# Adjacency layer with residual and norm on eight cores: the last block's first 24 steps joined to the second group

## The diff under test

The steps are cut into four stretches in place of three. The first group is as it was. Then four blocks, the second group's three and the last block, go through steps 0 to 23 together, in chunks of 4 steps by 512 columns. Then the second group goes alone through steps 24 to 63 in nine chunks of four steps and two of two, and the last block through steps 24 to 63 in the same cut. What the joint stretch gathered for the last block (sums of x and of the degree) is folded, multiplied by the weights and added into `last_ps`. `xw` is made for steps 24 to 63 only, in five parts, and the extra product by the identity that began `last_ps` is gone.

```diff
-GROUPS = (4, 3, 1)
-STEPS = ((4,) * 16, (4,) * 16, (2, 2) + (4,) * 14 + (2, 2))
...
-X_PARTS = 8
-PART = NB // X_PARTS
+SETS = (4, 3, 1)
...
+JOINT_STEPS = 24
+JOINT_BLOCKS = SETS[1] + SETS[LAST]
+GROUPS = (SETS[0], JOINT_BLOCKS, SETS[1], SETS[LAST])
...
+FROM = (0, 0, JOINT_STEPS, JOINT_STEPS)
+STEPS = ((4,) * 16, (4,) * 6, (4,) * 9 + (2, 2), (4,) * 9 + (2, 2))
+PART = 8
+X_PARTS = (NB - JOINT_STEPS) // PART
...
-TURN_AT = (4, 5, 7, 9, 11, 12, 14, 16)
-PRODUCT_AT = (5, 6, 8, 10, 12, 13, 15, 17)
-START_LAST_AT = 23
+TURN_AT = (4, 6, 8, 10, 12)
+PRODUCT_AT = (5, 7, 9, 11, 13)
...
-DEGREES_AT = (None, 2, 5)
+DEGREES_AT = (None, 2, 2)
...
                     dve.wait_ge(chunk_summed, c.index)
-                    nc.vector.tensor_tensor(part[:, :], part[:, :], src, ALU.add).then_inc(chunk_summed, 1)
...
+                    if c.steps < SUM_STEPS:
+                        dve.wait_ge(sums_folded, c.set * FOLDS + 1)
+                    to = part[:, 0:c.steps, 0:blocks, :]
+                    nc.vector.tensor_tensor(to, to, src, ALU.add).then_inc(chunk_summed, 1)
...
+            def fold_joint():
 
                 for f in range(FOLDS):
...
                     if f == 0:
-
-                        dve.wait_ge(chunk_summed, GROUP_END[g])
+                        dve.wait_ge(chunk_summed, JOINT_END)
                     else:
...
+                        dve.wait_ge(joint_folded, f)
+                    fold(1, f, slice(SETS[1], JOINT_BLOCKS)).then_inc(joint_folded, 1)
...
             def multiply_last(c):
 
+                if c.number == 0:
+                    pe.wait_ge(xw_copied, X_PARTS)
                 for s in range(c.steps):
                     j = c.first + s
                     for nodes in HALVES:
                         at = s * c.cols + nodes.start
-                        last = nc.tensor.matmul(last_ps[nodes, 0:D + 1], ring[:, c.slot, at:at + P // 2], xw[:, j, :],
-                                                start=False, stop=(j == NB - 1), skip_group_check=True)
+                        last = nc.tensor.matmul(last_ps[nodes, 0:D + 1], ring[:, c.slot, at:at + P // 2],
+                                                xw[:, j - JOINT_STEPS, :], start=(j == JOINT_STEPS), stop=(j == NB - 1), skip_group_check=True)
...
                 last.then_inc(zn_made, 1)
+                if g == 1:
+
+                    nc.tensor.matmul(last_ps[:, 0:D], hT[g][:, SETS[g] * P:JOINT_BLOCKS * P], w_neigh, start=False,
+                                     stop=False, skip_group_check=True)
...
                 last.then_inc(deg_made, 1)
+                if g == 1:
+
+                    pe.wait_ge(joint_folded, FOLDS)
+                    nc.tensor.matmul(last_ps[:, D:D + 1], sums[g][:, 0, SETS[g], :], ones[:, :], start=False,
+                                     stop=False, skip_group_check=True)
```

More of the change, by code:

```diff
@@ L16 @@
 LN_EPS = 1e-5
-GROUPS = (4, 3, 1)
-STEPS = ((4,) * 16, (4,) * 16, (2, 2) + (4,) * 14 + (2, 2))
-LAST = len(GROUPS) - 1
-BASE = [sum(GROUPS[:g]) for g in range(len(GROUPS))]
-X_PARTS = 8
-PART = NB // X_PARTS
+SETS = (4, 3, 1)
+LAST = len(SETS) - 1
+START = [sum(SETS[:g]) for g in range(len(SETS))]
+JOINT_STEPS = 24
+JOINT_BLOCKS = SETS[1] + SETS[LAST]
+GROUPS = (SETS[0], JOINT_BLOCKS, SETS[1], SETS[LAST])
+BASE = (START[0], START[1], START[1], START[LAST])
+SET = (0, 1, 1, LAST)
+FROM = (0, 0, JOINT_STEPS, JOINT_STEPS)
+STEPS = ((4,) * 16, (4,) * 6, (4,) * 9 + (2, 2), (4,) * 9 + (2, 2))
+PART = 8
+X_PARTS = (NB - JOINT_STEPS) // PART
 SLOTS = 14
@@ L32 @@
 TRANSPOSE_OWN_AT, SELF_PART_AT = 2, 3
-TURN_AT = (4, 5, 7, 9, 11, 12, 14, 16)
-PRODUCT_AT = (5, 6, 8, 10, 12, 13, 15, 17)
-START_LAST_AT = 23
+TURN_AT = (4, 6, 8, 10, 12)
+PRODUCT_AT = (5, 7, 9, 11, 13)
 NEIGHBOURS_AT = (None, 2, 1)
-DEGREES_AT = (None, 2, 5)
+DEGREES_AT = (None, 2, 2)
 ENDING_AT = 4
 CENTRE_AT = 3
-assert sum(GROUPS) == OWN and all(sum(s) == NB for s in STEPS) and max(GROUPS) * P <= BANK
-assert GROUPS[LAST] == 1 and PART * D <= BANK and OWN <= PART
+assert sum(SETS) == OWN and all(f + sum(s) in (JOINT_STEPS, NB) for f, s in zip(FROM, STEPS))
+assert SETS[LAST] == 1 and max(GROUPS) * P <= BANK and PART * D <= BANK and OWN <= PART
 F32 = mybir.dt.float32
@@ L53, in __init__ @@
         self.index, self.group, self.number, self.first, self.steps = index, group, number, first, steps
+        self.set = SET[group]
         self.cols = GROUPS[group] * P
@@ L63, in plan_chunks @@
     for g, steps in enumerate(STEPS):
-        for number, s in enumerate(steps):
-            chunks.append(Chunk(len(chunks), g, number, sum(steps[:number]), s, at))
+        for i, s in enumerate(steps):
+            number = sum(c.set == SET[g] for c in chunks)
+            chunks.append(Chunk(len(chunks), g, number, FROM[g] + sum(steps[:i]), s, at))
             at += chunks[-1].width
@@ L71 @@
 SLOT_WIDTH = max(c.width for c in CHUNKS)
-GROUP_END = [1 + max(c.index for c in CHUNKS if c.group == g) for g in range(len(GROUPS))]
+GROUP_END = [1 + max(c.index for c in CHUNKS if c.set == g) for g in range(len(SETS))]
+JOINT_END = 1 + max(c.index for c in CHUNKS if c.group == 1)
 SUMMED = GROUP_END[LAST - 1]
@@ L110, in gnn_resnorm @@
         w_neigh_pair = sb("w_neigh_pair", [P, 2 * D])
-        sums = [sb(f"sums{g}", [P, SUM_STEPS * n * P]) for g, n in enumerate(GROUPS[:LAST])]
+        sums = [sb(f"sums{g}", [P, SUM_STEPS, n, P]) for g, n in enumerate((SETS[0], JOINT_BLOCKS))]
         x_pairs = sb("x_pairs", [P, PART // 2, P])
-        xw = sb("xw", [P, NB, D + 1])
+        xw = sb("xw", [P, NB - JOINT_STEPS, D + 1])
         xT = sb("xT", [D + 1, OWN, P])
-        hT = [sb(f"hT{g}", [P, n * P]) for g, n in enumerate(GROUPS[:LAST])]
+        hT = [sb(f"hT{g}", [P, n * P]) for g, n in enumerate((SETS[0], JOINT_BLOCKS))]
         z_self = sb("z_self", [P, OWN, D])
@@ L179, in gnn_resnorm @@
         sums_folded = sem("sums_folded")
+        joint_folded = sem("joint_folded")
         deg_made = sem("deg_made")
@@ L193, in own @@
         def own(g):
-            return range(BASE[g], BASE[g] + GROUPS[g])
+            return range(START[g], START[g] + SETS[g])
         def cols(g):
-            return slice(BASE[g], BASE[g] + GROUPS[g])
+            return slice(START[g], START[g] + SETS[g])
         def zn(g, k):
@@ L202, in zn @@
                 return last_ps[:, 0:D]
-            return zn_ps[g][:, (k - BASE[g]) * D:(k - BASE[g] + 1) * D]
+            return zn_ps[g][:, (k - START[g]) * D:(k - START[g] + 1) * D]
         block = ctx.enter_context(nc.Block())
@@ L221, in _ @@
             sp.wait_ge(out_made, LAST)
-            sp.dma_start(out[:, 0:BASE[LAST], :], out_sb[:, 0:BASE[LAST], :]).then_inc(out_stored, 16)
+            sp.dma_start(out[:, 0:START[LAST], :], out_sb[:, 0:START[LAST], :]).then_inc(out_stored, 16)
             sp.wait_ge(tail_step, step(LAST, "OUT"))
@@ L270, in copy_hT @@
                 act.wait_ge(chunk_multiplied, GROUP_END[g])
-                nc.scalar.activation(hT[g][:, :], hT_ps[g][:, 0:GROUPS[g] * P], ACT.Copy).then_inc(hT_copied, 1)
+                nc.scalar.activation(hT[g][:, :], hT_ps[g][:, 0:hT[g].shape[1]], ACT.Copy).then_inc(hT_copied, 1)
             def make_norm(g):
@@ L294, in _ @@
                 last.then_inc(out_made, 1)
-            k = BASE[LAST]
+            k = START[LAST]
             act.wait_ge(tail_step, step(LAST, "Z"))
@@ L308, in add_chunk @@
             def add_chunk(c):
-                part, half = sums[c.group], c.width // 2
+                part, blocks, half = sums[c.set], GROUPS[c.group], SUM_STEPS // 2
                 dve.wait_ge(chunk_landed[c.slot], c.landing)
-                src = ring[:, c.slot, 0:c.width]
+                src = ring[:, c.slot, 0:c.width].rearrange("p (s k n) -> p s k n", s=c.steps, n=P)
                 if c.number < 2:
-                    to = part[:, c.number * half:(c.number + 1) * half]
-                    nc.vector.tensor_tensor(to, src[:, 0:half], src[:, half:c.width], ALU.add).then_inc(chunk_summed, 1)
+                    to = part[:, c.number * half:(c.number + 1) * half, :, :]
+                    nc.vector.tensor_tensor(to, src[:, 0:half, :, :], src[:, half:, :, :],
+                                            ALU.add).then_inc(chunk_summed, 1)
@@ L317, in add_chunk, with fold @@
                 else:
                     dve.wait_ge(chunk_summed, c.index)
-                    nc.vector.tensor_tensor(part[:, :], part[:, :], src, ALU.add).then_inc(chunk_summed, 1)
-            def fold_sums(g):
+                    if c.steps < SUM_STEPS:
+                        dve.wait_ge(sums_folded, c.set * FOLDS + 1)
+                    to = part[:, 0:c.steps, 0:blocks, :]
+                    nc.vector.tensor_tensor(to, to, src, ALU.add).then_inc(chunk_summed, 1)
+            def fold(g, f, blocks):
+                steps = SUM_STEPS >> f + 1
+                to = sums[g][:, 0:steps, blocks, :]
```

(66 more changed lines are left out.)

## What the kernel has to compute

```python
def ref(X, adj, W, b):                       # X [8192, 64], adj [8192, 8192] of 0 and 1, all fp32
    deg = clip(sum(adj, axis=1) + 1, 1)
    h_neigh = (adj @ X + X) / deg
    z = concat([X, h_neigh], axis=1) @ W + b
    out = relu(z)
    return out / maximum(norm(out, axis=1), 1e-12)
x = layernorm(x + ref(x, adj, W, b), eps=1e-5)
```

## The kernel as it stood

| what | value |
|---|---|
| time before, median of 2 runs (range) | 124.19 us (123.79 to 124.58) |
| the profiled execution's own time | 125.11 us |
| its span, slowest core (core 0) | 123.6 us |
| spans of the other seven cores | 119.9 to 122.0 us |
| mean granted clock, cores 0, 5, 7, the other five | 0.975, 0.986, 0.992, 0.995 to 1.000 |
| PE, DVE, ACT busy on core 0 | 72%, 61%, 16% |
| bytes moved by DMA on core 0 | 36.10 MB, mean 292 GB/s |

### Its profile

One profiled execution on the slowest core, in us unless ns is written; L12 is line 12 of the kernel. 1 busy time (PEld: TensorE's weight loads), 2 busy tenths in 40 slices (PEclk: granted clock), 3 DMA queues, 4 the chain that ended last, 5 costly groups with the idle time before them and its releaser, 6 DMA issues.

```text
span 123.6 us, 1926 instructions; the slowest of 8 cores (119.9 to 123.6 us)
## 1 busy us (share of the span) xinstructions
PE 88.7 (72%) x676; PEld 47.1 (38%) x676; DVE 75.5 (61%) x116; ACT 19.2 (16%) x44; POOL 1.0 (1%) x9
## 2 busy tenths in 40 slices
PE   0000089999999969999989999769456487894940
PEld 0000023357354343436434566233112134783930
DVE  2000033679668738875679686999987499346143
ACT  0000500031222111113111130000023101002311
POOL 3000000000000000000000000000000000000000
PEclk9999999999999999999999999999999999999595
DMA  3968999999999999999999999999999999995100
GB/s 85 257 225 285 310 326 342 316 329 337 337 331 337 339 337 326 326 347 326 336 344 316 346 342 341 323 334 332 335 290 316 306 308 327 342 344 181 62 28 11
DMA packets 7785, 36.10 MB, mean 292 GB/s; under 512 B 992, under 2 KB 1760, under 8 KB 5600
## 3 DMA queue, kind: packets, MB, share of 16 engines
q1 hardware_dynamic: 7632, 35.92, 88.7%
q10 hardware_dynamic: 144, 0.07, 0.3%
HBM read 35.72 MB, written 0.26 MB: 291 GB/s over the span
## 4 chain that ended last, share of the span: by engine, by line
DMA 45%; SPq 36%; PE 8%; issue 4%; DVE 4%; DVEq 0%
DMA ring<-adj 45%; SPq L218 36%; PE last_ps L508 8%; DVE sums L320 2%; PE deg_ps L588 1%; SPq L211 0%; DVE z L431 0%; DVE out_sb L471 0%; DVE square L437 0%; SPq L216 0%; DVE y L463 0%; SPq L215 0%; DVE y_centred L466 0%; DVE inv_std L469 0%; DVE m L455 0%
## 5 line engine op out<-in xcount | busy, mean ns | idle before, releaser
L497 PE MATMUL hT_ps<-ring,x_sb 128*64 128x512 f32 (+1 forms) x256 | 57.6, 574 | 27.6 <-DMA ring<-adj 27.4
L320 DVE TENSOR_TENSOR sums<-sums,ring 128x2048 f32<-128x2048 f32 (+1 forms) x28 | 56.6, 2023 | 19.0 <-DMA ring<-adj 18.8
L497 PEld LDWEIGHTS hT_ps<-ring,x_sb 128*64 128x64 f32 x256 | 18.1, 141 | 54.3 <-issue 50.6
L316 DVE TENSOR_TENSOR sums<-ring 128x1024 f32<-128x1024 f32 (+1 forms) x4 | 4.3, 1088 | 15.7 <-DMA ring<-adj 15.7
L508 PE MATMUL last_ps<-xw,ring 128*64 128x65 f32 x256 | 10.8, 246 | 2.2 <-issue 1.7
L508 PEld LDWEIGHTS last_ps<-xw,ring 128*64 128x64 f32 x256 | 10.0, 160 | 3.1 <-issue 2.8
L541 PEld LDWEIGHTS z_self_ps<-w_neigh_pair,x_pairs 128*128 128x128 f32 x64 | 7.8, 191 | 4.7 <-issue 4.7
L541 PE MATMUL z_self_ps<-w_neigh_pair,x_pairs 128*128 128x128 f32 x64 | 9.1, 285 | 0.0
L265 ACT ACTIVATE xw<-z_self_ps 128x512 f32<-128x512 f32 x8 | 4.8, 599 | 19.1 <-PE z_self_ps L541 19.1
L262 ACT ACTIVATE x_pairs<-last_ps 128x512 f32<-128x512 f32 x8 | 4.8, 596 | 12.5 <-PE last_ps L526 12.5
L526 PEld LDWEIGHTS last_ps<-identity,x_sb 128*128 128x128 f32 x32 | 3.4, 141 | 6.3 <-issue 6.3
(11 more groups left out here) (63 smaller groups left out, 33.3 us busy)
## 6 DMA issues: line engine op xcount, KB each, us to landing
ring<-adj SPq DMA_DIRECT2D x16, 1024.0 KB, 33.2
ring<-adj SPq DMA_DIRECT2D x16, 768.0 KB, 29.4
ring<-adj SPq DMA_DIRECT2D x14, 256.0 KB, 13.6
x_sb<-x SPq DMA_DIRECT2D x1, 2048.0 KB, 11.0
ring<-adj SPq DMA_DIRECT2D x4, 128.0 KB, 15.8
out<-out_sb SPq DMA_DIRECT2D x1, 224.0 KB, 1.9
params_sb<-params ACTq DMA_DIRECT2D x1, 64.0 KB, 11.1
out<-out_sb SPq DMA_DIRECT2D x1, 32.0 KB, 1.5
```

The source lines that it names most:

```text
L316: nc.vector.tensor_tensor(to, src[:, 0:half], src[:, half:c.width], ALU.add).then_inc(chunk_summed, 1)
L320: nc.vector.tensor_tensor(part[:, :], part[:, :], src, ALU.add).then_inc(chunk_summed, 1)
L497: last = nc.tensor.matmul(hT_ps[g][half * D:(half + 1) * D, 0:c.cols], x_sb[:, j, :], ring[:, c.slot, s * c.cols:(s + 1) * c.cols], start= ...
```

## A guess before measuring

The adjacency stream paces the kernel until the last block, then TensorE's last records, with VectorE's second-group ending just ahead; 0.8 to 1.5 us on an undisturbed core plus 0.5 to 1 us on the slowest: 124.2 less 1.7 is 122.5 us, range 121.0 to 124.3.

## Timing with the edit

Change in run time: +0.76%.

The changed kernel is slower: 125.27 us median of 30 runs (124.03 to 126.98) against 124.32 us for the kernel before (29 runs, 122.91 to 126.28); the ratio is 1.0076, 95% interval 1.0051 to 1.0101. Repeated later beside the experiments, where both kernels ran faster, it was 123.67 against 122.49 us, ratio 1.0141 (1.0093 to 1.0189). The range that was predicted, 121.0 to 124.3 us, does not hold the result.

The account below looks back on a forecast made before the run.

Parts of the forecast that it names:

- the limit that decides: VectorE's ending of the second group: 5.3 us from degree to shift, moved to about 109 to 114.3 us, a second limit.
- the second group's degree at about 109 us: Start of VectorE's ending of the second group in the changed kernel, claimed to end at 114.3 us.
- the 4.5 us foreseen: On TensorE, the last block's stretch was to start some 4.5 us later, with 40 steps in place of 64.
- TensorE's end: End of TensorE's last-block records on core 4: from 115.75 us to near 114 us, or 114.9 with a stop.
- the 1.75 foreseen: Gain at TensorE's end on core 4, from 115.75 us to near 114 us if no stop occurs.
- its 5.4 us of records: TensorE's time for the last block's 160 records, at 0.034 us a record.
- the forecast gain: Whole kernel: 1.7 us off 124.2 us; an undisturbed core was to gain 0.8 to 1.5 us.
- The stop in TensorE's records: TensorE standing 1.86 us at 110.12 us in the last block on core 4, read as instruction supply.
- The rival to the other side: VectorE's 3 us more adds and early degrees halve TensorE's clock all last block: near 126.8 us; slower by over 2%: 0.05.
- The clock's share: Slowest core, half-clock records behind the stop: fewer records at the end, or no stop, gain an estimated 0.5 to 1 us.

## Looking back

### Why the prediction was wrong

**The main cause.** The prediction had 122.5 us; measured were 125.27 us against 124.32 before. It saw the limit that decides and put it too early. VectorE's ending of the second group (degree, z, norm, residual, statistics and shift of three blocks) would run "to 114.3 us", just ahead of the last block's own. On core 4 it ran from 112.18 us to 117.9 us, 2.2 us beyond TensorE's last record, and the last block's own ending stands behind it on VectorE. Leaving out that ending alone took the changed kernel from 123.67 to 121.72 us, from 1.4% slower than the kernel before to no slower (0.9969, interval 0.9929 to 1.0010).

**The step that failed: when the ending can start.** The prediction had the second group's degree at about 109 us, and showed no working for it; it came at 112.18 us. With 24 of the last block's steps moved ahead, the second group's last records end on TensorE at 106.95 + 0.87 = 107.82 us on core 4. In the kernel before they end at 103.57 us, by this row of its timeline:

```profile
102.06 1.51 PE L497 MATMUL hT_ps<-ring,x_sb 128*64 128x384 f32 x8 [0.94 <-DMA ring<-adj]
```

That is 4.25 us later, close to the 4.5 us foreseen. From there the degree took another 4.36 us, because TensorE works in its given order: three chunks of the last block (0.69, 0.69 and 0.61 us), a wait of 0.42 us for data, the products with the weights (0.81 and 0.22 us), then the degrees (0.77 us). In the kernel before the same wait, from the end of the second group to its degree, was 4.61 us (103.57 to 108.18). The prediction had the 108.18 us before it and could have carried it over: 108.18 + 4.25 = 112.4 us. That this comes within 0.3 us is partly chance. Before, the wait held 80 records of the last block, and now it holds 48, a wait for data and one more product.

**Moving an end moves what hangs on it.** The ending, from degree to the end of the shift, took 5.3 us before and 5.7 us after; the 0.4 us more is a later start of ScalarE's norm, whose cause was not tested. Before, 64 steps of the last block lay over it, and it was through at 113.5 us, 2.2 us ahead of TensorE's end at 115.73 us. With 40 steps over it, it was through 2.2 us behind TensorE's end at 115.71 us. With 16 joint steps in place of 24 the time was 1.0043 of the kernel before; with 24, on the same chip, it was 1.0141.

**TensorE's end: the gain was mis-sized too.** The prediction moved it from 115.75 to 114 us, or to 114.9 us with a stop. On core 4 it stayed at 115.71 us (115.73 before). The mean of the eight cores went from 115.99 to 115.95 us in the first pair of traces and from 114.49 to 113.76 us in the later pair, one execution of each kernel, so 0.0 to 0.7 us were gained of the 1.75 foreseen. The term that was too small is the work between the records. From the second group's end, 103.57 + 4.5 = 108.1 us by the prediction's own shift, its 5.4 us of records lead to 113.5 us, which leaves 0.5 us for degrees, products and waits. From the second group's last record to the last block's it took 7.6 us (mean of the cores of the first trace): 5.4 us of records, 2.0 us of products and degrees and 0.2 us of waits.

**The sum, put right.** Means of eight cores in the later pair of traces, changed kernel against the kernel before: TensorE ends 0.73 us sooner, VectorE takes the last degree 2.05 us behind it in place of 0.11 us (1.94 us lost), and the last block's own ending takes 2.98 us in place of 2.68 us (0.30 us lost). That is 1.51 us slower; the median times of the two kernels in that comparison differ by 1.18 us. With the second group's ending left out TensorE ends 0.76 us sooner than in the kernel before and the last degree follows at once, but the last block's own ending takes 3.24 us, 0.56 us more. So the forecast gain is missing even there.

**The last block's own ending, 0.3 us longer.** Its relu on ScalarE started 0.82 us behind its z on VectorE (118.17 to 118.99 us), and 0.38 us before the change (116.12 to 116.50 us). At 118.17 us ScalarE was in the second group's output, 1.10 us from 117.98 us on. That was read from the traces. The run without the ending, in which ScalarE has nothing before it, had a chain of 3.2 us there, so the cause of this term stays open.

**The stop in TensorE's records.** The prediction read the 1.86 us for which TensorE stood without a releaser as instruction supply, not data. The runs bear out that it is not data. In the kernel before it stands ahead of the last 112 or 113 of 676 records, that is behind 563 or 564. With 16 joint steps (592 records) it stands ahead of the last 27 or 28, behind 564 or 565, in the middle of a chunk, where the kernel waits for nothing, and on core 6 while no data moved at all. In the changed kernel, with 548 records, it is on no core. So the stop hangs on the place in TensorE's instruction stream. The Trainium skill, "Runtime: NRT & Kernel Launch", section "Instruction fetch mechanics", says that instructions come in blocks of 256 through a DMA queue of the engine's own and that crossing a block is mostly hidden. A fixed place agrees with the first. If the stop is such a crossing, it was not hidden: it cost 0.8 to 2.2 us on 15 of the 16 cores in two traces of the kernel before, and with 16 joint steps 0.2 to 1.35 us, or nothing that the trace shows. With 16 joint steps the instruction queue moved 4 packets and in the kernel before 5, so the packets do not settle it, and that instruction supply is the cause stays argued and not shown.

**The rival to the other side.** It was that more adds and an early request for degrees make TensorE stand and its clock fall, near 126.8 us, about 2.5 us over the time before. In the two traces of the changed kernel it did not happen: on core 4 of the first TensorE stood 0.4 us and ran its last 112 records in 3.49 us at clock 1.00. VectorE's added work did not slow the stream: VectorE still waited 0.4 to 1.05 us at a time for data between its adds in front of the second group's end, and on core 4 the stream was down to 72 GB/s at 112 to 114 us, no later than before (191 GB/s). It was close, though. With the degrees asked for one chunk sooner still, TensorE's last 112 records ran in part at half clock on two of eight cores, in 5.01 and 4.71 us.

**The clock's share was foreseen as a gain.** The price is there in single cores: 113 records behind the stop took 5.2 us at half clock where they took 3.6 us at full, and the changed kernel's last 112 took 3.5 to 4.3 us, all at full clock. But the distance of slowest from median core moved by no amount that could be told apart, and the gain of 0.5 to 1 us did not show in the time.

### What to carry to other kernels

When a stage is moved later to shorten the one behind it, list all that hangs on the moved end, on every engine, and carry each over with the distance it had in the trace before; here that is 4.4 us to the degree and 5.7 us of VectorE behind it, 10.1 us in all, against 7.9 us that TensorE took on core 4 from the same point to its end. The part that a long last stage hides is a budget: here it had 2.2 us to spare, and the change took 4.4. Where an engine works in a fixed order, try to ask first for a result that another engine starts a long chain from, until its own inputs are what it waits for. Asking 0.61 us sooner brought 0.27 us in the traces here, and no gain in time that is clear of the noise.

### What the runs showed of the hardware

- TensorE stood for 0.8 to 2.2 us at one fixed place in its instruction stream, on 15 of 16 cores in two traces, while the adjacency stream was running, and for 0.2 to 1.35 us, or not at all that could be seen, where the same place came as the stream ran dry.
- Behind this stop some cores ran their next records at half clock: 113 records took 5.19 us on two cores of one run (granted clock 0.50 to 0.52 at 112 to 114 us) and 3.62 us on others of the same run. The stop is not needed for it: in the kernel that asks for the degrees one chunk earlier, which has no such stop, two cores of eight fell to 0.50 and 0.52 too.
- VectorE's fp32 adds took 2.29 us for 2048 elements a partition, 1.76 us for 1536 and 0.96 us for 768: halving a chunk costs 0.16 us more. The Trainium skill, "VectorE: DVE Perf Modes", section "The TRN2 errata — SBUF-src ops pay a fixed extra latency per instruction", gives (N+151)/0.96 ns for this add; the traces agree within 0.01 us at all three sizes.
